# Where ScalarE issues a step's block loads: behind the first chunk copy, or a third each behind the second, fourth and sixth

## What was changed

The loads of a step are issued at three places instead of one. The list of the step is split with a stride of three: its first (and fourth) load follows the second chunk's copy, its second load the fourth's, its third load the sixth's. Before, all follow the first chunk's copy, the copy of the summed parts and the cast of the indices. Their number, size, order and waits stay.

```diff
+LOAD_BEHIND = (1, 3, 5)
...
                             if v == (3 if i < MIXED_UNTIL else 0):
                                 copy_part(i * U + (s - 2), (i + s) % 2, 1)
                                 index(i * U + s + 1)
-                                for u in loads_at[i * U + s]:
+                            if v in LOAD_BEHIND:
+                                m = LOAD_BEHIND.index(v)
+                                for u in loads_at[i * U + s][m::len(LOAD_BEHIND)]:
                                     load_unit(act, u)
```

## The computation

```python
edge_index = jnp.stack([src, dst])
# layer 0: relational sum over in-edges, 4 basis matrices, 32 edge types
h_src = h[src]
msg_b = jnp.einsum('ei,bio->ebo', h_src, weight)
msg = jnp.einsum('ebo,eb->eo', msg_b, w_comp[etype]) * edge_norm[:, None]
x = layernorm(x + relu(segment_sum(msg, dst, 6250) + bias))
# layer 1: weighted mean over in-edges and the node itself
norm = deg_inv[dst] * ew
out = segment_sum(norm[:, None] * (x @ W)[src], dst, 6250) + b
x = layernorm(x + out)
```

## Where the time went without the edit

| what | value |
|---|---|
| median of three runs | 2894.34 us |
| the profiled execution, its span | 2880.8 us, 2879.1 us |
| PE busy, mean granted clock | 1916.9 us (67%), 0.773 of full |
| ScalarE busy (DMA issues not counted) | 852.0 us (30%) |
| GpSimd busy | 1493.0 us (52%) |
| VectorE busy | 1287.7 us (45%) |
| block loads issued by ScalarE | 208, most of 374.5 KB or 321.0 KB, the first at 880.6 us, the last at 2741.5 us |
| partial loads issued by ScalarE | 48 of 53.5 KB |
| ScalarE's queue per issue, median | 330 ns (block), 444 ns (partial) |

### Its profile

One profiled execution on the slowest core, in us unless ns is written; L12 is line 12 of the kernel. 1 busy time (PEld: TensorE's weight loads), 2 busy tenths in 40 slices (PEclk: granted clock), 3 DMA queues, 4 the chain that ended last, 5 costly groups with the idle time before them and its releaser, 6 DMA issues.

```text
span 2879.1 us, 61490 instructions
## 1 busy us (share of the span) xinstructions
PE 1916.9 (67%) x22006; PEld 1407.6 (49%) x22006; DVE 1287.7 (45%) x3606; ACT 852.0 (30%) x2171; POOL 1493.0 (52%) x1590
## 2 busy tenths in 40 slices
PE   3566566566665676767676766767676776766777
PEld 2344344343444454545454544545455554555566
DVE  6464444444444444544444444434444344344435
ACT  3333323332333332232223232222322223222212
POOL 4555555555555555555555555555545455454430
PEclk8767767777667777777877777778788888788787
DMA  4232333323233344333333334333233342333375
GB/s 99 78 128 68 111 103 106 101 92 98 65 98 105 110 116 115 86 111 104 99 86 108 94 89 112 101 105 88 81 102 100 105 113 74 93 106 89 95 244 186
DMA packets 195126, 300.01 MB, mean 104 GB/s; under 512 B 66230, under 2 KB 132459, under 8 KB 188687
## 3 DMA queue, kind: packets, MB, share of 16 engines
q1 hardware_dynamic: 93736, 162.31, 16.0%
q10 hardware_dynamic: 50983, 82.41, 9.8%
q0 software_dynamic: 50112, 51.41, 9.7%
HBM read 187.43 MB, written 108.56 MB: 103 GB/s over the span
## 4 chain that ended last, share of the span: by engine, by line
PE 54%; issue 20%; another core or an unknown queue 14%; ACT 5%; DVE 3%; ACTq 3%; DMA 0%; DVEq 0%; SPq 0%
PE coefs_ps L1307 7%; PE coefs_ps L1341 6%; PE node_ps L1217 6%; PE types_ps L1217 5%; PE sums_ps L1217 5%; PE dense_ps L1217 5%; PE sums_ps L1241 5%; PE sums_ps L1254 4%; ACT room L1019 4%; PE node_ps L1227 2%; PE coefs_ps L1202 2%; ACTq L614 2%; PE types_ps L1227 1%; PE sums_ps L1227 1%
## 5 line engine op out<-in xcount | busy, mean ns | idle before, releaser
L787 POOL DMA_INDIRECT gathered_rows<-in_x,idx x1559 | 1473.1, 945 | 1285.0 <-ACT idx L893 692.6
L1854 DVE TENSOR_TENSOR dve_ps<-coefs_ps,edges 128x32 f32<-128x32 f32 x196 | 38.9, 199 | 1182.4 <-remote 683.7
L1019 ACT COPY room<-dense_ps 128x294 f32 x390 | 168.8, 433 | 807.9 <-PE dense_ps L1217 321.9
L1832 DVE TENSOR_TENSOR first_room<-first_room,dve_ps 128x1024 bf16<-128x1024 bf16 x585 | 365.2, 679 | 0.0
L1241 PE MATMUL sums_ps<-gathered_rows,chunk_factors 128*32 128x64 f32 x3118 | 178.2, 262 | 214.3 <-issue 187.6
L1217 PE MATMUL dense_ps<-first_room 128*128 128x245 bf16 x1170 | 245.7, 322 | 53.4 <-issue 46.4
L1307 PE MATMUL coefs_ps<-room,x_nodes 128*64 128x107 f32 x2632 | 217.2, 310 | 88.6 <-issue 70.6
L1217 PE MATMUL sums_ps<-first_room 128*128 128x245 bf16 (+1 forms) x1170 | 262.5, 339 | 16.6 <-issue 16.5
L1019 ACT COPY room<-sums_ps 128x294 f32 (+1 forms) x390 | 171.0, 438 | 340.5 <-remote 209.6
L1217 PE MATMUL types_ps<-first_room 128*128 128x245 bf16 x1170 | 254.5, 336 | 14.8 <-issue 14.3
L1217 PE MATMUL node_ps<-first_room 128*128 128x245 bf16 x1170 | 243.6, 323 | 21.4 <-issue 21.2
(11 more groups left out here) (300 smaller groups left out, 2548.4 us busy)
## 6 DMA issues: line engine op xcount, KB each, us to landing
acc_room<-block_table ACTq DMA_DIRECT2D x147, 374.5 KB
block_table<-room SPq DMA_DIRECT2D x11, 2621.5 KB
type_rows<-in_edge_type SPq DMA_DIRECT2D x260, 96.0 KB
gathered_rows<-in_x,idx POOLq DMA_INDIRECT x1559
block_table<-room SPq DMA_DIRECT2D x9, 2247.0 KB
acc_room<-block_table ACTq DMA_DIRECT2D x56, 321.0 KB
block_table<-room SPq DMA_DIRECT2D x9, 1872.5 KB
block_table<-room SPq DMA_DIRECT2D x10, 1498.0 KB
```

The source lines that it names most:

```text
L787: pool.indirect_dma_start(gathered_rows[:, s, j, 0:D], None, rows, bass.IndirectOffsetOnAxis(ap=idx[:, s, j:j + 1], axis=0)).then_inc(rows ...
L1019: nc.scalar.copy(blocks_out[:, h % 2, :, bass.ds(offset, nodes)], dense_ps[j % 4][:, 0:nodes * TILES].rearrange("p (w h) -> p h w", h=TILE ...
L1832: last = nc.vector.tensor_tensor(lo_hot[:, w, q0:q1, :, :], lo_hot[:, 2, q0:q1, :, :], part_of_weights(w), ALU.mult)
```

## Measured

The kernel needs nearly the same time, 0.39% more.

The changed kernel took 2901.29 us (median of 42 runs, 2873.32 to 2921.36), the kernel before 2886.99 us (median of 42 runs, 2863.67 to 2906.0). The ratio is 1.0039, 95% interval 1.0024 to 1.0053: slower by about 11 us by the ratio, which is used from here on (the two medians themselves are 14.3 us apart), where a gain of 20 us had been forecast. The two profiled executions differ by more than that, 2879.1 and 2906.6 us, so the differences read from the two traces are larger than those of the medians.

The account below looks back on a forecast made before the run. Where block loads are issued, about 880 to 2740 us, PE was taken to set the time. Loads cost 24 us by count, 58 us at most; half of a middle 40 us was kept: 2894 - 20 = 2874 us, range 2852 to 2899.

Parts of the forecast that it names:

- The loads ahead of the second chunk's copy make PE wait; 24 to 58 us of that is theirs: Seam of a step's fifth chunk: PE's idle there should go almost wholly; 24 us by count, 58 us upper bound.
- The count that gave 24 us: PE's waits of 54.2 and 50.8 us less 48.7 and 32.2 us at the rate without loads: 5.5 + 18.6.
- The wait lies on the path that sets the end, so half of what goes is a gain: PE's wait for the second chunk's copy, on the chain that ended last: from a middle of 40 us, about 20 kept.
- What comes back comes in waits for later copies: PE's next wait takes back part of the gain, as later copies stand behind a load each; half of 40 us kept.
- The way to the slower side: a unit that comes late, or a later load in the way of a later copy, 2933 us: PE late some 0.3 us in each of about 130 steps, nothing won; slower by over 0.5% had chance 0.12.

## Review

### Why the prediction was wrong

The change frees the second chunk's copy on ScalarE from the block loads ahead of it, so that PE waits less before the seam of a step's fifth chunk (three short matmuls that write into the bank of the next chunk; "the seam" below). The prediction said that this wait would go, that 20 us of it would be left as a gain, and that the kernel would take 2874 us. It took 2901 us, just above the range of 2852 to 2899 us, against 2887 us of before, a ratio of 1.0039.

**The cause of the missing gain is that PE's idle time only moved: the wait that was freed at the seam, 54.0 to 20.4 us in the last 51 steps, came back as stops in PE's later rows of short matmuls, 97.4 to 140.3 us.** It is not where the later loads stand. These runs tell that, each by its ratio to the kernel before:

- With all loads behind the second chunk's copy the wait is freed and most of the transfers run early again (25.1 us of them beside the short matmuls, 66.9 with the change): 1.0045 (1.002 to 1.007). With all of them behind the sixth: 1.0042 (1.0021 to 1.0063), though this kernel's profile also has 10.7 us of waits for late loads. The change, in between: 1.0039 (1.0024 to 1.0053). Where the loads stand makes no difference that these intervals show.
- The change with the second chunk's copy held up again by useless writes on ScalarE: 1.0009 (0.9985 to 1.0034). The stops are back at 99.7 us with the late loads still there, and no loss is clear of the noise, though this interval overlaps the change's.
- The kernel before with its wait made longer by the same writes: 0.9977 (0.9958 to 0.9996). The wait is 101.5 us, the stops are 65.7 us, and the kernel is, if anything, faster.

**Where the time won went.** In the last 51 of the 195 steps (775.7 us before, 799.6 us after) PE waited at the seam for 54.0 us before and 20.4 us after. In the rows of short matmuls that follow in each step (the short-matmul rows: those of the block, of the loaded units and of the coefficients) it stood still for 97.4 us before and 140.3 us after, in more stops of at most 1.2 us that no recorded wait explains. A second pair of profiles gave 64.1 and 14.6 us at the seam, 91.2 and 143.0 us in the stops. PE's whole idle time in these steps hardly moved: 228.5 and 235.1 us before, 229.6 and 236.2 us after.

**Why it is slower and not just equal** is shown in part. For the same matmuls PE was busy 547.2 and 539.2 us in these steps before, 570.0 and 560.1 us after, some 22 us more. Two parts of it can be read from the trace. A matmul behind a stop is not overlapped by its predecessor and adds some 270 ns of busy time to PE, where one in a row adds some 54 ns, both at 2.4 GHz; of the 2840 matmuls of the block and the units 150 (144) stood behind a gap of over 0.1 us before and 182 (187) after, so 32 x 0.22 = 7 us (43 x 0.22 = 9 us). And fewer of the 2840 ran at 2.4 GHz: 74.8% (74.2%) before, 67.4% (72.8%) after; one at 1.2 GHz adds about 38 ns more, which makes 0.074 x 2840 x 38 ns = 8 us in the first pair and 1.5 us in the second. The rest was not taken apart. Nor is all of it tied to the stops: with the second copy held up again, PE was still busy 560.3 us and the steps took 785.9 us, though the stops were those of before; that kernel's profile is a single one. The whole profiled executions are 27.5 us apart in the first pair and 17.6 us in the second, more than the 11 us by the ratio, so the 22 to 24 us of the last 51 steps are those of these executions and not a mean. The 81 steps ahead of them gained about 3 us in both pairs (1127.9 to 1125.2 us, 1139.9 to 1136.7 us).

The Trainium skill, "TensorE: Matmul & The Clock Gate", section "HAM oscillation — how this bites in real kernels", warns of idle gaps of PE between matmuls that send its clock back to 1.2 GHz. The clock here does go up and down between the two levels (in the changed kernel 0.50 of full from 2382 to 2386 us, 1.00 from 2390 to 2398 us), and in the last 51 steps it was lower with the change, 0.79 in both profiles against 0.82 and 0.81. But it does not carry the outcome: with all loads behind the second chunk it was 0.81 there and 0.765 over whole runs, for the kernel before on the same chip 0.762 over whole runs, and the kernel was still slower; with the wait lengthened it was 0.80 there, and nothing was lost.

**The steps of the prediction, one by one.**

- *The loads ahead of the second chunk's copy make PE wait; 24 to 58 us of that is theirs.* Right in kind: the wait fell by 57 us between 880 and 2740 us, from 105.0 to 48.3 us, the upper end of that range. The count that gave 24 us was too small. It took the rate of the stretch without loads as what must stay, which is 81 us, and 48.3 were left; between the same two profiles that rate itself fell from 27.4 to 20.6 us per 630 us, where the change does nothing.
- *The wait lies on the path that sets the end, so half of what goes is a gain.* This step failed: of the 57 us freed nothing was left, and the kernel lost 11 us. The chain of the profile did lead through that wait, with 2% for the load issues and 4% for the copies, and a chain says what ended last, not what the time would be without it. What stood next in line was PE's own pace through the short matmuls, and in the profile before that was already visible: the lines of the block, the units and the coefficients had 97.4 us of stops in the last 51 steps against 54.0 us at the seam. The prediction did not look at them.
- *What comes back comes in waits for later copies.* Wrong place. PE's seam waits for the copies of the other banks grew from 6.1 to 14.9 us in 880 to 2000 us and fell from 8.8 to 1.0 us in 2000 to 2740 us, which is nothing in sum; the time came back as stops without a recorded releaser.
- *The way to the slower side: a unit that comes late, or a later load in the way of a later copy, 2933 us.* Not what happened. PE waited 0.9 us for a loaded unit in the changed kernel, and with all loads behind the sixth copy, the latest place tried, 10.7 us for units and partials together. The waits for later copies hardly changed in sum.

**What stays open** is what the stops are. They are not made by the loads' traffic: 71.5 us of it fell into the short-matmul rows in the changed kernel with the second copy held up, 5.2 us in the kernel before, and the stops were the same (99.7 and 97.4 us). Their beat is a hint: successive stops end one or two times some 0.72 us apart, in 135 of 135 cases before and 178 of 181 after, which points to something regular that lets PE go on; what it is, the traces do not name. One candidate is the supply of PE's instructions, since a row of short matmuls uses them up fastest, two per matmul and one matmul in about 54 ns at 2.4 GHz. No run here tried it, and the instants of the recorded instruction packets do not fall together with the stops: of 182 stops before, 27 ended within 1.5 us of a packet's end, where chance alone would give 23, and of 232 after 26, where it would give 27. Nor does any run tell whether the recording of each instruction takes part. The Trainium skill, "Runtime: NRT & Kernel Launch", section "Instruction fetch mechanics", says that instructions are fetched in 16 KiB blocks and that crossing a block is mostly hidden. The block size agrees with the trace, whose main instruction queue moved 178 packets of 16384 bytes; whether the crossing is hidden in the short-matmul rows, no run here shows.

### What to carry to other kernels

A wait that the chain of the profile names is worth its length only if the engine behind it can use the time. Before freeing it, look at what that engine does next: if its later work already shows many short stops that nothing recorded explains, the time may go there, as it did here. The cheap test is the opposite of the change: make the wait longer with idle work, and if the time does not rise, do not expect a gain from shortening it.

### What the runs showed of the hardware that was not expected

256 useless writes of about 0.29 us each on ScalarE, in the path of a copy for which PE waits, raised PE's wait for it in the last 51 steps from 64.1 us (54.0 in another profile) to 101.5 us and left the kernel at 0.9977 of its time. PE's idle time in these steps was 225.6 to 244.1 us in eight profiles of six kernels, however it was split between one recorded wait and stops in the rows of short matmuls. Successive stops end one or two times 0.72 us apart, in 135 of 135 cases before and 178 of 181 after. And the same kernel took 2887 us on one chip and 2916 or 2910 us in the later sessions, a difference at least twice the 11 us of the change: only ratios to runs of the same session can be compared.
